# A GRU with an int8 layer behind it, one core: C12 ahead of C21, the inverse scale on ScalarE, the n products first

## The chip, the cores and the metric

The kernel runs on one core of one Trainium2 chip. The metric is the device time of one execution in microseconds, as the median of several runs; three runs of the kernel before the change gave 669.77 us (669.64 to 670.34).

## The reference

A GRU reads 64 sequences (B = 64) of 64 tokens (T = 64) with 512 features (D = 512); its states go, token by token, through a linear layer with int8 weights, and the result is added to the input:

```
for each token t:
    gi = x[t] @ W_ih + b_ih ;  gh = h @ W_hh + b_hh        # 512 -> 1536, gates r, z, n
    r = sigmoid(gi_r + gh_r) ; z = sigmoid(gi_z + gh_z)
    n = tanh(gi_n + r * gh_n)
    h = (1 - z) * n + z * h
# per token, on the states h:
scale = max(max|h|, 1e-7) / 127 ;  q = clip(round(h / scale), -128, 127)
ffn   = float16((q @ weight.T) * scale * w_scale + bias)
out   = x + ffn
```

## The kernel before, in words

**Steps and trips.** The recurrence runs one token after the other: 64 steps. Four steps make a trip (`BODY = 4`, step `s` = 0 to 3), 16 trips in all; two tokens are a pair, on 128 rows. State and gates lie with 64 sequences by two halves of the columns on 128 rows. Each engine has its own program, and semaphores join them.

**One step.** TensorE makes the products of the transposed state with W_hh (`h_products`: 8 of 512 columns at L909 for r and z, 8 of 256 at L916 for n, for which the profile counts 16 each). VectorE adds the input's part to the r and z columns (L817), ScalarE takes the sigmoid (L532), VectorE works on n (L823, L827, L835), ScalarE takes tanh (L538), VectorE multiplies by 1 - z (`omz`, L842) and adds z·h (L845), which gives the new `h`. GpSimd makes `zh` and `omz` (L433, L434). TensorE transposes `h` (L896), ScalarE copies the result into SBUF (`copy_hT`, L505), and the next step's products may start.

**Fill and rest.** While the gates are made, TensorE has other work, written out by hand for each step: the *fill* stands between `h_products` and the transposes of `h` (`wino_fill`), and the *rest* behind the transposes, beside the copy (`wino_rest`). This work is the inputs' part x·W_ih for later tokens, and the int8 layer of earlier pairs (`ffn_products`, 4 matmuls; `transpose_inv`).

**Input products.** Each product is three fp32r matmuls of 512 columns (high·high, low·high, high·low parts). Trips 2 to 13 use a Winograd-Strassen scheme for two pairs at a time: seven products P1 to P7 in place of eight for the r and z columns, and plain products N1, N2 for n. VectorE takes the sums out of PSUM: C11 (`take_c11`), C12 (`take_c12`, needs P3 and the sum v), C21 (`take_c21`, needs P4 and the sum u3), C22, each two instructions at L608, and n by `take_n`, four at L601. `wino_begin` says what VectorE does at the start of each step, ahead of L817:

- s = 0: `make_v`, C21, C12 of the trip before, then `quantize` of a pair (L750 two times, L755, L759)
- s = 1: `take_n` of N2, C22, `scale_acc` (L769)
- s = 2: the sums p1_sum and u2 (L644, L650), `quantize`, u3
- s = 3: `take_n` of N1, C11, `scale_acc`

Of the fills, s = 0 holds the four matmuls of the int8 layer and N2 (12 matmuls), with P1's first half as rest; s = 2 holds the int8 layer, P2 (6) and three of N1's four chunks (9), with the fourth chunk as rest; s = 3 ends with half of P4 as rest.

**The inverse scale.** Behind each step `row_max` finds max|h| and the scale on VectorE. In even steps (s = 0 and 2), right behind L835, `invert` makes the reciprocal of the scales of the pair just finished (L710, 128 numbers) and spreads it over 128 columns (`inv_wide`, L713); TensorE transposes that (`transpose_inv`, L925), mostly in the step after; `quantize` multiplies by it. In the step t = 62 alone, `late_fill` transposes it within the same step.

Of the kernel before, what the change touches and what calls it, by code (L numbers as in the profile page):

```python
# [6 lines left out]
def gru_int8_kernel(nc, x_cols, x, cond, W_ih, W_hh, b_ih, b_hh, weight_t, w_scale, ffn_bias, out):  # L7
# [8 lines left out]
    K = D // P  # L16
# [15 lines left out]
    with ctx:  # L32
# [99 lines left out]
        ffn_consts_loaded, w8_loaded = sem("ffn_consts_loaded"), sem("w8_loaded")  # L132
        zeroed, ident_ready = sem("zeroed"), sem("ident_ready")
        warm_ready, x0_lo_ready = sem("warm_ready"), sem("x0_lo_ready")
        biases_ready, ffn_w_ready = sem("biases_ready"), sem("ffn_w_ready")
        wih_hi_ready, wih_lo_ready = sem("wih_hi_ready"), sem("wih_lo_ready")
        x_loaded = [sem("x_loaded0"), sem("x_loaded1")]
# [344 lines left out]
        @block.scalar  # L482
        def _(act):
            def split_x_hi(p, s, nth=0):

                if is_pair(p):
                    if isinstance(p, int) and p <= PLAIN:
                        wait(act, gi_done[2], p - 1)
                    elif s == 0:
                        act.wait_ge(n1_done, (p - PLAIN) // 2 if isinstance(p, int) else nth)  # L490
                    else:
                        act.wait_ge(n2_done, nth + 1)
                    act.wait_ge(x_loaded[s], 8 * (p - s) + 16 * s)
                    act.activation(x_hi[:, s], x_raw[:, s], ACT.Copy).then_inc(x_hi_ready, 1)  # L494

            def copy_qT(i, bank_):

                act.wait_ge(tail_qT_done, i + 1)
                act.activation(tail_qT[:, i].rearrange("p j n -> p (j n)"), bank_[:, 0:HALF], ACT.Copy, bias=-MAGIC
                               ).then_inc(tail_qT_ready, 1)  # L500

            def copy_hT(t_next, slot):

                act.wait_ge(hT_done, t_next + 1)
                act.activation(hT[:, slot].rearrange("p k b -> p (k b)"), ps_hT[:, 0:2 * P], ACT.Copy  # L505
                               ).then_inc(hT_ready, 1)

            for piece in range(3 * K):
                k, cols = piece // 3, slice((piece % 3) * RZ, (piece % 3 + 1) * RZ)
                if piece in (0, 2):  # L510
                    part = slice(piece, piece + 2)
                    act.wait_ge(x0_loaded[piece // 2], 16)
                    act.activation(x_hi[:, 0, part], x_raw[:, 0, part], ACT.Copy).then_inc(x0_hi_ready, 1)
                act.wait_ge(wih_loaded[piece], 16)
                act.activation(wih_hi[:, k, cols], wih[:, k, cols], ACT.Copy).then_inc(wih_hi_ready, 1)
                if piece == 8:
                    split_x_hi(1, 1)
            copy_hT(0, 0)

            def body(trip):  # L520
                for s in range(BODY):
                    t = BODY * trip + s
                    pair = 2 * trip + s // 2
                    if is_wino(trip) or trip == W_LAST + 1:
                        if s < 2:
                            split_x_hi(2 * trip + 2 + s, s, trip - W_FIRST)
                        if s == 0 and is_wino(trip):
                            for i, count in ((S3, 1), (S1, 2), (S2, 3), (S4, 4)):
                                act.wait_ge(s_ready, 4 * (trip - W_FIRST) + count)
                                act.activation(s_hi[:, i], s_raw[i], ACT.Copy).then_inc(s_hi_ready, 1)  # L530
                    act.wait_ge(rz_pre_ready, t + 1)
                    act.activation(rz[:], ps_rz[:], ACT.Sigmoid).then_inc(rz_ready, 1)  # L532
                    if isinstance(t, int) and t == 0:
                        split_x_hi(2, 0)
                    if is_step(t, T - 1):
                        copy_qT(0, ps_gi[1])
                    act.wait_ge(n_pre_ready, t + 1)
                    act.activation(gate, gate, ACT.Tanh).then_inc(n_ready, 1)  # L538

                    if is_step(t, T - 1):  # L540
                        act.wait_ge(tail_ffn_done, 1)
                        act.activation(tail_acc[:], ps_gi[2][:, 0:HALF], ACT.Copy, scale=tail_scale[:, 0]
                                       ).then_inc(tail_acc_ready, 1)
                        act.wait_ge(tail_x_loaded, 64)
                        act.activation(ps_gi_d[:, HALF:], tail_x[:, 1], ACT.Copy).then_inc(tail_x1_ready, 1)
                        copy_qT(1, ps_hT)
                        act.wait_ge(tail1_y_ready, 1)
                        act.dma_start(out_steps[T - 1, :, HALF:], tail_y[HEADS[1], 1]).then_inc(tail_stored, 16)
                        act.wait_ge(last_y_ready, 1)
                        act.dma_start(out_steps[T - 3], y_tok[B:P, 0]).then_inc(tail_stored, 16)  # L550
                        continue
                    if s % 2 == 0:
                        wait(act, scaled_ready, pair - 1)
                    copy_hT(t + 1, (s + 1) % RING)
                    if isinstance(trip, int) and trip < W_FIRST:
                        if s % 2 == 0 and t > 0:
                            split_x_hi(pair + 2, s // 2)
                        if 1 <= t <= 4:
                            act.wait_ge(t_ready, t)
                            act.activation(t_hi[:, (T3, T1, T2, T4)[t - 1]], t_raw[(T3, T1, T2, T4)[t - 1]], ACT.Copy  # L560
                                           ).then_inc(t_hi_ready, 1)
            steps(act, body)


        @block.vector
        def _(dve):
            dve.memset(warm[:], 1.0).then_inc(warm_ready, 1)
            dve.memset(ones[:], 1.0)
            for piece in range(3 * K):
                k, cols = piece // 3, slice((piece % 3) * RZ, (piece % 3 + 1) * RZ)  # L570
                if piece in (0, 2):
# [92 lines left out]
            def wino_begin(trip, s):  # L664

                nth = trip - W_FIRST
                if s == 0:
                    if after_wino(trip):
                        make_v(nth - 1)
                        take_c21(nth - 1)  # L670
                        take_c12(nth - 1)
                    else:
                        take_gi(PLAIN - 1, 1, 0)
                    quantize(2 * trip - 2, 0, BODY * trip)
                elif s == 1:
                    if not after_wino(trip):
                        take_gi(PLAIN - 1, 1, 1)
                    take_n(ps_gi[2], 1, n2_done, nth + 1, n2_taken)
                    if after_wino(trip):
                        take_c22(nth - 1)  # L680
                    scale_acc(2 * trip - 2, 0)
                elif s == 2:
                    take_p1(nth)
                    make_u2(nth)
                    quantize(2 * trip - 1, 1, BODY * trip + 2)
                    make_u3(nth)
                else:
                    take_n(ps_gi[1], 0, n1_done, nth + 1, n1_taken)
                    take_c11(nth)
                    scale_acc(2 * trip - 1, 1)  # L690
# [15 lines left out]
            def invert(p, ps, rows, u, nth):  # L706

                if is_pair(p):
                    dve.wait_ge(scale_ready, u + 1)
                    dve.reciprocal(inv[rows], scale[rows, ps]).then_inc(inv_ready, 1)  # L710
                    dve.wait_ge(inv_ready, nth + 1)
                    wait(dve, inv_cols_done, nth)
                    dve.tensor_scalar(inv_wide[rows], ones[rows], inv[rows], None, ALU.mult  # L713
                                      ).then_inc(inv_wide_ready, 1)

            def tail_step(i):

# [154 lines left out]
        def _(pe):  # L872
# [239 lines left out]
            def wino_fill(trip, s):  # L1112
# [9 lines left out]
                    p7(trip, 0)  # L1122
                elif s == 2:
                    ffn_products(2 * trip - 1)
                    for c in range(2):
                        p2(trip, c)
                    for c in range(K - 1):
                        n1(trip, c)
                else:
                    transpose_inv(2 * trip)  # L1130
                    for c in range(2):
                        p5(trip, c)
                    for c in range(2):
                        p3(trip, c)
                    p4(trip, 0)

            def wino_rest(trip, s):

                if s == 0:
                    p1(trip, 0)  # L1140
                elif s == 1:
                    p7(trip, 1)
                elif s == 2:
                    n1(trip, K - 1)
                else:
                    p4(trip, 1)

# [115 lines left out]
```

## Time and profile before

| | us |
|---|---|
| median of 3 runs | 669.77 (669.64 to 670.34) |
| profiled execution, its own time | 671.89 |
| span of the profiled execution, first to last instruction | 668.6 |
| TensorE busy (matmuls) | 652.4 (98%) |
| VectorE busy | 518.6 (78%) |
| GpSimd busy | 295.9 (44%) |
| ScalarE busy | 137.2 (21%) |
| mean granted clock of TensorE | 0.999 |

The span is one execution seen by the profiler; its own time stands 3.29 us above it. Matmuls are pipelined and their ends are modelled, so that two that follow each other overlap in the records; the busy share is therefore no measure of waiting, and what counts is the spacing of starts and the idle time ahead of an instruction.

### The profile page before, as it was taken

To read this page: it belongs to the slowest core of one execution; us is meant where nothing else is said; L and a number is where in the kernel's file an instruction comes from. 1 tells how busy PE (TensorE), PEld (TensorE's weight loads), DVE (VectorE), ACT (ScalarE), POOL (GpSimd) and SP (SyncE) were. 2 spreads that over 40 slices of the span, in tenths; PEclk is the share of its full clock that TensorE was granted. 3 is DMA by queue.
4 is the path that set the end of the run, shared out by engine and by line. 5 is a ranking of instruction groups with operands and counts; after the bars stand their busy time and mean duration, and the time that the engine had idled before them with its cause. 6 is when DMAs were issued, how large, how long until landed. Compare 5 with 4: busy or idle time off the path is not lost.

```text
span 668.6 us, 10535 instructions
## 1 busy us (share of the span) xinstructions
PE 652.4 (98%) x3435; PEld 366.0 (55%) x3466; DVE 518.6 (78%) x1126; ACT 137.2 (21%) x295; POOL 295.9 (44%) x353
## 2 busy tenths in 40 slices
PE   7999999999999999999999999999999999999996
PEld 4655655655645555555655645555555655645543
DVE  6666767788787887888788787887888788786776
ACT  5212212121121212112121121212112121111111
POOL 1325646544544635435544544635435544533224
PEclk9999999999999999999999999999999999999999
DMA  8801221020111102011021111102011020121111
GB/s 278 280 1 45 70 60 49 17 64 32 32 47 43 38 29 55 32 39 47 16 63 31 31 47 45 37 28 55 31 39 47 16 63 31 31 64 32 31 33 48
DMA packets 21427, 34.72 MB, mean 52 GB/s; under 512 B 3232, under 2 KB 6688, under 8 KB 21408
## 3 DMA queue, kind: packets, MB, share of 16 engines
q1 hardware_dynamic: 21248, 34.29, 17.4%
q8 instruction: 10, 0.16, 0.1%
q10 hardware_dynamic: 160, 0.20, 0.1%
q14 instruction: 9, 0.07, 0.0%
HBM read 26.08 MB, written 8.39 MB: 52 GB/s over the span
## 4 chain that ended last, share of the span: by engine, by line
PE 78%; DVE 13%; issue 5%; POOL 1%; DMA 1%; SPq 1%; ACT 0%; DVEq 0%; POOLq 0%; ACTq 0%
PE ps_rz L909 27%; PE ps_gi_rz L1012 17%; PE ps_n L916 13%; PE ps_gi_rz L888 4%; DVE gi L608 4%; PE ps_gi_n L1012 3%; PE ps_hT L896 3%; PE ps_gi_d L1012 2%; PE ps_gi_n L888 2%; PE ps_ffn L933 2%; DVE scaled L750 1%; DVE ps_rz L817 1%; PE ps_hT L925 1%; DMA wih<-W_ih 1%; DVE h L845 1%
## 5 line engine op out<-in xcount | busy, mean ns | idle before, releaser
L909 PE MATMUL ps_rz<-whh,hT 128*64 128x512 f32 x1024 | 233.8, 598 | 0.0
L433 POOL TENSOR_TENSOR zh<-rz,h 128x256 f32<-128x256 f32 x64 | 46.9, 732 | 316.2 <-ACT rz L532 316.2
L909 PEld LDWEIGHTS ps_rz<-whh,hT 128*64 128x64 f32 x1024 | 67.7, 136 | 133.2 <-issue 110.4
L916 PE MATMUL ps_n<-whh,hT 128*64 128x256 f32 x1024 | 121.4, 379 | 0.0
L916 PEld LDWEIGHTS ps_n<-whh,hT 128*64 128x64 f32 x1024 | 73.5, 137 | 64.3 <-issue 36.6
L532 ACT ACTIVATE rz<-ps_rz 128x512 f32<-128x512 f32 x64 | 38.2, 597 | 267.9 <-DVE ps_rz L817 267.9
L817 DVE TENSOR_TENSOR ps_rz<-ps_rz,gi 128x512 f32<-128x512 f32 x64 | 44.6, 696 | 45.3 <-PE ps_rz L909 45.3
L608 DVE TENSOR_TENSOR gi<-ps_gi_rz,wih 64x512 f32<-64x512 f32 x72 | 49.5, 688 | 14.4 <-PE ps_gi_rz L1012 13.1
L505 ACT ACTIVATE hT<-ps_hT 128x256 f32<-128x256 f32 x64 | 24.6, 384 | 131.6 <-PE ps_hT L896 131.6
L364 POOL TENSOR_TENSOR x_lo<-x_raw,x_hi 128x512 fp32r<-128x512 f32 x31 | 40.0, 1290 | 23.7 <-ACT x_hi L494 23.7
L538 ACT ACTIVATE ps_n<-ps_n 128x256 f32<-128x256 f32 x64 | 23.6, 368 | 107.5 <-DVE ps_n L835 107.5
L1012 PE MATMUL ps_gi_rz<-wih_hi,x_hi 128*128 128x512 f32 x96 | 43.0, 448 | 0.0
L842 DVE TENSOR_TENSOR ps_n<-ps_n,omz 128x256 f32<-128x256 f32 x64 | 27.4, 427 | 16.2 <-ACT ps_n L538 13.9
L232 POOL TENSOR_TENSOR ffn<-acc_scaled,fbias_row 128x512 f16<-128x512 f32 x30 | 38.8, 1295 | 0.0
L1012 PE MATMUL ps_gi_rz<-wih_lo,x_hi 128*128 128x512 f32 x96 | 37.9, 395 | 0.0
L823 DVE TENSOR_TENSOR ps_n<-ps_n,bias_hh 128x256 f32<-128x256 f32 x64 | 27.7, 433 | 13.0 <-PE ps_n L916 12.1
L1012 PE MATMUL ps_gi_rz<-wih_hi,x_lo 128*128 128x512 f32 x96 | 37.5, 390 | 0.0
L236 POOL TENSOR_TENSOR y_tok<-x_tok,ffn 128x512 f32<-128x512 f32 x30 | 34.9, 1165 | 4.0 <-POOL ffn L232 2.5
L601 DVE TENSOR_TENSOR gi<-ps_gi_rz,bias_rzn 64x256 f32<-64x256 f32 x48 | 20.2, 422 | 20.9 <-PE ps_gi_rz L1012 20.4
L404 POOL TENSOR_TENSOR s_lo<-wih,s_hi 128x256 fp32r<-128x256 f32 x48 | 34.8, 736 | 0.0
L933 PE MATMUL ps_ffn<-ffn_w,q 128*128 128x512 bf16 x93 | 25.1, 379 | 4.8 <-issue 4.8
L827 DVE TENSOR_TENSOR ps_n<-ps_n,rz 128x256 f32<-128x256 f32 x64 | 27.7, 432 | 2.2
(164 smaller groups left out, 1105.5 us busy)
## 6 DMA issues: line engine op xcount, KB each, us to landing
x_raw<-x_cols SPq DMA_DIRECT2D x31, 256.0 KB, 2.6
x_tok<-x SPq DMA_DIRECT2D x62, 128.0 KB, 2.6
out<-y_tok SPq DMA_DIRECT2D x61, 128.0 KB, 2.3
wih<-W_ih SPq DMA_DIRECT2D x12, 256.0 KB, 5.8
whh<-W_hh SPq DMA_DIRECT2D x4, 512.0 KB, 7.9
whh<-W_hh SPq DMA_DIRECT2D x4, 256.0 KB, 9.7
wih<-b_ih SPq DMA_DIRECT2D x2, 256.0 KB, 3.4
wih<-b_hh SPq DMA_DIRECT2D x2, 256.0 KB, 5.3
```

What stands on the lines that cost most here:

```text
L232: eng.tensor_tensor(ffn16[:], acc_scaled[:], fbias_row[:], ALU.add).then_inc(ffn16_ready, 1)
L236: eng.tensor_tensor(y_tok[:, s], x_tok[:, s], ffn16[:], ALU.add).then_inc(y_ready, 1)
L364: pool.tensor_tensor(x_lo[:, s], x_raw[:, s], x_hi[:, s].bitcast(F32), ALU.subtract).then_inc(x_lo_ready, 1)
L433: pool.tensor_tensor(zh[:], rz[:, HALF:RZ], h[:, s % 2], ALU.mult).then_inc(zh_ready, 1)
L532: act.activation(rz[:], ps_rz[:], ACT.Sigmoid).then_inc(rz_ready, 1)
L608: return dve.tensor_tensor(gi[rows, ps, t2, 0:RZ], bank_[tok], addend[tok], ALU.add)
L817: dve.tensor_tensor(ps_rz[:], ps_rz[:], gi[:, ps, t2, 0:RZ], ALU.add).then_inc(rz_pre_ready, 1)
L888: last = pe.matmul(gi_bank(p, i)[:], xs[:, ps, k], ws[:, k, cols], start=(k == 0 and part == 0), stop=(k == K - 1 and part == 2))
L909: last = pe.matmul(ps_rz[half * B:(half + 1) * B, :], hT[:, slot, 2 * j + kh], whh[:, k, half * RZ:(half + 1) * RZ], start=(i == 0), stop= ...
L916: last = pe.matmul(ps_n[half * B:(half + 1) * B, 0:HALF], hT[:, slot, 2 * j + kh], whh[:, k, N0 + half * HALF:N0 + (half + 1) * HALF], sta ...
L933: last = pe.matmul(ps_ffn[:], q[:, 2 * j + kh], ffn_w[:, k], start=(i == 0), stop=(i == K - 1))
L1012: last = pe.matmul(bank_[:], xs, ws, start=(first and part == 0), stop=(final and part == 2))
```

## The change

Three edits. First, at the start of the first step of a trip, VectorE takes C12 in front of C21. Second, `inv_wide` is made by ScalarE, behind its tanh of the same step, as a copy of a tile of ones with the reciprocal as scale; VectorE keeps the reciprocal, which now waits until the `inv_wide` of the pair before was made. `ones` gets a semaphore for the first use. Third, in the third step of a trip all four chunks of N1 stand first in the fill, then half of P2, and the other half of P2 is the rest.

```diff
@@ scalar, in body, behind tanh
                     act.activation(gate, gate, ACT.Tanh).then_inc(n_ready, 1)
+                    if s % 2 == 0 and is_pair(pair - 1):
+                        if isinstance(trip, int) and pair == 1:
+                            act.wait_ge(ones_ready, 1)
+                        act.wait_ge(inv_ready, pair)
+                        wait(act, inv_cols_done, pair - 1)
+                        act.activation(inv_wide[:], ones[:], ACT.Copy, scale=inv[:]).then_inc(inv_wide_ready, 1)
@@ vector
-            dve.memset(ones[:], 1.0)
+            dve.memset(ones[:], 1.0).then_inc(ones_ready, 1)
@@ vector, wino_begin, s == 0
                         make_v(nth - 1)
+                        take_c12(nth - 1)
                         take_c21(nth - 1)
-                        take_c12(nth - 1)
@@ vector, invert
                     dve.wait_ge(scale_ready, u + 1)
+                    wait(dve, inv_wide_ready, nth)
                     dve.reciprocal(inv[rows], scale[rows, ps]).then_inc(inv_ready, 1)
-                    dve.wait_ge(inv_ready, nth + 1)
-                    wait(dve, inv_cols_done, nth)
-                    dve.tensor_scalar(inv_wide[rows], ones[rows], inv[rows], None, ALU.mult
-                                      ).then_inc(inv_wide_ready, 1)
@@ tensor, wino_fill, s == 2
                     ffn_products(2 * trip - 1)
-                    for c in range(2):
-                        p2(trip, c)
-                    for c in range(K - 1):
+                    for c in range(K):
                         n1(trip, c)
+                    p2(trip, 0)
@@ tensor, wino_rest, s == 2
-                    n1(trip, K - 1)
+                    p2(trip, 1)
```

VectorE at the start of the first step of a trip, in the loop. `ps_gi_rz0` is the bank of P4 (C21), `ps_gi_rz1` that of P3 (C12). Before:

```order
L662 TENSOR_TENSOR wih<-ps_gi_n,wih 128x512 [waits u2_step_ready,p5_done]
L608 TENSOR_TENSOR gi<-ps_gi_rz0,wih 64x512 [waits u3_ready,p4_done]
L608 TENSOR_TENSOR gi<-ps_gi_rz0,wih 64x512
L608 TENSOR_TENSOR gi<-ps_gi_rz1,wih 64x512 [waits v_ready,p3_done]
L608 TENSOR_TENSOR gi<-ps_gi_rz1,wih 64x512
```

The same place in the changed kernel, whose line numbers are a few higher:

```order
L669 TENSOR_TENSOR wih<-ps_gi_n,wih 128x512 [waits u2_step_ready,p5_done]
L615 TENSOR_TENSOR gi<-ps_gi_rz1,wih 64x512 [waits v_ready,p3_done]
L615 TENSOR_TENSOR gi<-ps_gi_rz1,wih 64x512
L615 TENSOR_TENSOR gi<-ps_gi_rz0,wih 64x512 [waits u3_ready,p4_done]
L615 TENSOR_TENSOR gi<-ps_gi_rz0,wih 64x512
```

The pair that waits for P4 now stands second.

VectorE at the end of the first step, before:

```order
L835 TENSOR_TENSOR ps_n<-ps_n,gi 128x256 [waits n1_taken,r_hn_ready]
L710 RECIPROCAL inv<-scale 128x1 [waits scale_ready]
L713 TENSOR_SCALAR inv_wide<-ones,inv 128x128 [waits inv_cols_done,inv_ready]
L842 TENSOR_TENSOR ps_n<-ps_n,omz 128x256 [waits omz_ready,n_ready]
L845 TENSOR_TENSOR h<-ps_n,zh 128x256 [waits zh_ready,omz_n_ready]
```

and with the change:

```order
L839 TENSOR_TENSOR ps_n<-ps_n,gi 128x256 [waits n1_taken,r_hn_ready]
L718 RECIPROCAL inv<-scale 128x1 [waits inv_wide_ready,scale_ready]
L846 TENSOR_TENSOR ps_n<-ps_n,omz 128x256 [waits omz_ready,n_ready]
L849 TENSOR_TENSOR h<-ps_n,zh 128x256 [waits zh_ready,omz_n_ready]
```

One instruction of 128 columns is gone between the reciprocal and the product with 1 - z.

ScalarE in the first step of the changed kernel, where `inv_wide` now stands between tanh and the copy of the transposed state:

```order
L533 ACTIVATE rz<-ps_rz 128x512 [waits rz_pre_ready]
L539 ACTIVATE ps_n<-ps_n 128x256 [waits n_pre_ready]
L184 REGISTER_ALU [waits inv_ready]
L545 ACTIVATE inv_wide<-ones,inv 128x128 [waits inv_cols_done]
L505 REGISTER_ALU [waits scaled_ready]
L506 ACTIVATE hT<-ps_hT 128x256 [waits hT_done]
```

Before, the tanh and the copy were neighbours there, with only register work between them.

## Rows read from the trace of the kernel before

**Rows 1.** The page, part 1: busy time, share of the span and instructions of each engine.

```profile
PE 652.4 (98%) x3435; PEld 366.0 (55%) x3466; DVE 518.6 (78%) x1126; ACT 137.2 (21%) x295; POOL 295.9 (44%) x353
```

**Rows 2.** Waits: engine, line, whom it waited for; us in total, times, longest.

```profile
PEld ps_hT L896 <- DVE h L845: 12.2, 33, 0.7
```

**Rows 3.** Windows: from:to, length, busy us and instructions by engine, clock, DMA.

```profile
62.06:71.99 9.93, 9.77 (x53) 5.51 (x53) 6.78 (x17) 2.23 (x5) 1.50 (x3) 1.00 0.57 158
104.28:114.26 9.98, 9.82 (x54) 5.50 (x54) 7.24 (x16) 3.17 (x8) 6.59 (x9) 1.00 0.28 79
144.06:154.37 10.31, 9.99 (x53) 5.43 (x53) 9.74 (x22) 3.36 (x9) 5.72 (x8) 1.00 0.24 68
...
334.75:344.66 9.91, 9.91 (x55) 5.75 (x54) 7.94 (x17) 1.53 (x4) 4.48 (x6) 1.00 0.20 53
545.24:555.55 10.31, 9.99 (x54) 5.44 (x54) 9.75 (x22) 3.45 (x9) 5.64 (x8) 1.00 0.25 70
585.36:595.73 10.37, 9.99 (x54) 5.44 (x54) 9.81 (x22) 1.81 (x5) 4.26 (x6) 1.00 0.35 101
```

**Rows 4.** Timeline, 304.5 to 320.3 us: start, us, engine, line; in brackets the idle time.

```profile
304.54 3.65 PE L909 MATMUL ps_rz<-whh,hT 128*64 128x512 f32 x16
304.65 2.81 DVE L608 TENSOR_TENSOR gi<-ps_gi_rz,wih 64x512 f32<-64x512 f32 x4 [1.06 <-PE ps_gi_rz L1012]
...
309.08 0.69 DVE L817 TENSOR_TENSOR ps_rz<-ps_rz,gi 128x512 f32<-128x512 f32 x1
...
310.55 0.43 DVE L823 TENSOR_TENSOR ps_n<-ps_n,bias_hh 128x256 f32<-128x256 f32 x1
...
311.95 0.37 ACT L538 ACTIVATE ps_n<-ps_n 128x256 f32<-128x256 f32 x1 [1.55 <-DVE ps_n L835]
...
312.15 0.77 DVE L713 TENSOR_SCALAR inv_wide<-ones,inv 128x128 f32<-128x128 f32 x1
...
312.84 0.42 DVE L842 TENSOR_TENSOR ps_n<-ps_n,omz 128x256 f32<-128x256 f32 x1
...
313.00 0.39 PE L1012 MATMUL ps_gi_n<-wih_hi,x_lo 128*128 128x512 f32 x1
...
313.23 0.39 PE L1012 MATMUL ps_gi_n<-wih_lo,x_hi 128*128 128x512 f32 x1
313.30 0.42 DVE L845 TENSOR_TENSOR h<-ps_n,zh 128x256 f32<-128x256 f32 x1
...
313.78 0.44 PE L896 MATMUL ps_hT<-ident,h 128*128 128x128 f32 x2 [0.16 <-DVE h L845]
...
314.25 0.38 ACT L505 ACTIVATE hT<-ps_hT 128x256 f32<-128x256 f32 x1 [1.93 <-PE ps_hT L896]
...
318.55 0.70 DVE L817 TENSOR_TENSOR ps_rz<-ps_rz,gi 128x512 f32<-128x512 f32 x1 [0.96 <-PE ps_rz L909]
...
320.28 0.43 DVE L823 TENSOR_TENSOR ps_n<-ps_n,bias_hh 128x256 f32<-128x256 f32 x1 [0.29 <-PE ps_n L916]
```

**Rows 5.** The timeline of that trip's fourth step, 334.8 to 338.8 us.

```profile
334.86 1.73 DVE L601 TENSOR_TENSOR gi<-ps_gi_rz,bias_rzn 64x256 f32<-64x256 f32 x4 [1.70 <-PE ps_gi_rz L1012]
...
338.71 0.69 DVE L817 TENSOR_TENSOR ps_rz<-ps_rz,gi 128x512 f32<-128x512 f32 x1
```

**Rows 6.** Two lines by themselves: duration in ns, least/median/most, first and last start.

```profile
L713 DVE TENSOR_SCALAR inv_wide<-ones,inv x31: 285/777/1283, 49.2 to 649.0; 128x128 f32<-128x128 f32 x31
...
L542 ACT ACTIVATE wih<-ps_gi_n,tail_scale x1: 474/474/474, 658.4 to 658.4; 128x256 f32<-128x256 f32 x1
```

**Rows 7.** The timeline of the step t = 62, 648.8 to 650.4 us.

```profile
648.83 0.37 ACT L538 ACTIVATE ps_n<-ps_n 128x256 f32<-128x256 f32 x1 [1.80 <-DVE ps_n L835]
...
649.36 0.33 PE L925 MATMUL ps_hT<-ident,inv_wide 128*128 128x128 f32 x1 [0.15 <-DVE inv_wide L713]
...
649.53 0.59 PE L940 MATMUL ps_gi_rz<-warm 128*128 128x512 bf16 x2
...
650.17 0.20 PEld L896 LDWEIGHTS ps_hT<-ident,h 128*128 128x128 f32 x2 [0.54 <-DVE h L845]
```

More of the change, by code:

```diff
@@ L134, in gru_int8_kernel @@
         warm_ready, x0_lo_ready = sem("warm_ready"), sem("x0_lo_ready")
+        ones_ready = sem("ones_ready")
         biases_ready, ffn_w_ready = sem("biases_ready"), sem("ffn_w_ready")
```

## The prediction

> **What bounds the kernel now.** I read the busy shares first. TensorE is busy for 98% of the span [rows 1], and its work is the same in number and shape before and after this change. So the change can only take out TensorE's idle time, and the next view is who makes it wait. By the waits, the transposes of `h` wait for VectorE's last instruction of the step, 33 times and 12.2 us in all [rows 2]. That is the ceiling of what a faster gate chain can bring, and an optimistic one: this wait is counted from the last weight load, while the matmul ahead of it is still running.
>
> Then the length of a step in each place. The first step of a trip takes 10.31 us from trip 3 (144.06) to trip 13 (545.24), eleven times alike, and 10.37 us in trip 14 [rows 3]. A first step in which the state is not late has the same TensorE work (16 and 16 instructions of `h_products`, 4 of the int8 layer, 12 input matmuls, 2 transposes, 3 as rest) and takes 9.93 us in trip 1 and 9.98 in trip 2 [rows 3]. So each of the twelve loses 0.33 to 0.44 us. In the fourth step the busy time of the matmuls fills the whole 9.91 us [rows 3], so nothing waits there.
>
> The timeline of one first step shows why [rows 4]. Step start is 304.54. VectorE sat idle for 1.06 us, waiting for P4, then took C21 and C12 in 2.81 us, then quantized, and reached L817 only at 309.08. In the second step L817 stands at 318.55 with 0.96 us of idle time ahead of it, ended by the r and z products; with that step's start at 314.85 (304.54 plus 10.31) this is 3.70 us into the step. In the first step it is 4.54 us in: 0.84 us late. L823 follows L817 by 1.47 us through `row_max`, here at 6.01. Second, tanh ends at 312.32, but L842 starts at 312.84, because L713 (0.77 us) stands in between: 0.52 us more. On TensorE the last fill matmul starts at 313.23, 0.23 us behind the one before it, so that the transposes could start at 313.46; the state ends at 313.72, and 0.06 us later, at 313.78, they start.
>
> **The change part by part.**
>
> *C12 in front of C21.* Nothing is added or removed; four instructions trade places. v is made ahead of both, P3 ended in the fill of the fourth step, so C12's half of the 2.81 us (1.40 us) fits almost whole into the 1.06 us of idle time plus what follows: C12 runs from about 303.6 to 305.0, then C21, whose P4 was there at 304.65, to 306.4. Everything to L817 moves ahead by about 1.05 us, so L817 again waits for the products, at 3.70. The state comes 0.58 us sooner: L823 is then bound by the n products, as in the second step, where it starts at 320.28 with idle time ahead of it, 5.43 us in [rows 4]. Nothing is queued behind C21 that anyone needs early: P1, which must wait for C21, is the rest of this step, more than 7 us later [rows 4].
>
> *inv_wide to ScalarE.* VectorE loses L713 in 31 steps, of which those in the first steps of trips sit on the chain: L842 moves to the end of tanh, 0.49 us earlier with a gap of 0.03 us. ScalarE gains 31 instructions. Its slot lies between tanh's end at 312.32 and the copy at 314.25, 1.93 us [rows 4]; the copy will come about 0.4 us sooner, so 1.5 us are left. The price is not in the trace. Below: 0.285 us, the least that VectorE took for the same tile. Above: 0.474 us, ScalarE's one copy with a scale from memory, of twice the columns [rows 6]. I take 0.40, nearer to L542, the same kind of operation on the same engine. It fits three times over. The Trainium skill, "ScalarE: Activation LUTs", Rules for kernel authors, says the opposite of this edit: multiplications belong on VectorE, not on ScalarE. By its section What ACT_TABLE_LOAD costs, an estimate is 186 + 93 + 128·0.833 = 386 ns, against 285 ns of L713's least a loss of 0.10 us per pair wherever someone waits for it; by this rule the whole gain would be C12's, and the sum below would keep its 4.5 us and lose 0.15 where I take 0.16. The trace bears the rule out for the least of L713, not for its median of 777 ns [rows 6].
>
> Where does someone wait? Mostly `transpose_inv` stands in the next step, many microseconds later. Only at t = 62 TensorE waits in the same step: the transpose starts at 649.36, when L713 is just done. On ScalarE it starts behind tanh, which ends at 649.20, and ends near 649.64; with the 0.06 us seen above to pass it on, the transpose starts at 649.70, 0.34 us later. Two clock-keeping matmuls follow, and the transposes of `h`, which now wait at 650.17 for the state [rows 7]. Before, 0.17 + 2 · 0.23 = 0.63 us behind the transpose, TensorE could have started them at 649.99; now at 650.33. That costs 0.16 us, once. With 0.285 for the copy it is 0.05, with 0.474 it is 0.24.
>
> *N1 first.* In the third step the same matmuls run in another order. N1 waits for u2; VectorE makes that ahead of `quantize`, and the int8 layer, which needs `quantize`, stands ahead of N1 in the fill. So TensorE never comes to N1 before u2 is there. At the start of the fourth step VectorE no longer waits 1.70 us for N1's last chunk; instead C11 must wait for P2's last matmul, which takes N1's place, while `take_n` runs (1.73 us). L817 of the fourth step, now 3.96 us in (338.71 against 334.75), comes to 3.70 [rows 3, 5]. This is worth nothing: 3.70 + 1.47 and 3.96 + 1.47 both lie before or at the point at which the n products allow L823 (5.43), and the fourth step has no idle matmul time. I cost the edit at 0.
>
> *What is late next.* Either of the first two edits frees the first step by itself: the state is late by about 0.37 us, and they bring 0.58 and 0.49. Both together give no more than one, because TensorE's own work then sets the end. The step after starts from a shorter one: `take_n` of the second step (1.73 us by its twin), C22 (1.40) and `scale_acc` stand ahead of L817 [rows 4, 5]. They start when N2 is done, which against the step's start is up to 0.4 us later than now, out of 0.96 us of reserve. That holds, with 0.5 us.
>
> *Sum.* Eleven first steps go from 10.31 to 9.94 us: 11 × 0.37 = 4.07. Trip 14: 10.37 to 9.94, 0.43. Against it 0.16 at t = 62. Together 4.34 us. From the profiled execution's 671.89 us that gives 667.55; the median of the runs shown is 2.12 us below it, so 669.77 - 4.34 = 665.4 us. With 9.98 for the free step, 3.8 us are saved and the time is 666.0; with 9.93 and the cheap copy, 4.6 us and 665.2.
>
> **The rivals.**
>
> *The stall moves into the second step.* With no pause in the first step, VectorE's queue of the second has 0.5 us less. If N2 or the four `take_n` come later than I think, L817 there passes 3.70 and what was gained is lost in the second step, up to all of it: 669.5. For: VectorE is busy for 9.7 of 10.31 us in the first step [rows 3]. Against: 0.96 us of reserve [rows 4] against about 0.4 needed, and the work removed from VectorE. If half returns, 667.5.
>
> *ScalarE's queue delays the copy of the state (slower).* `inv_wide` stands in front of the copy in 31 even steps. If its wait for the reciprocal, or its own length, reaches beyond 1.5 us in the first steps, each further 0.1 us costs 12 × 0.1 = 1.2 us. To lose the 4.3 us and 1.34 us more (0.2%, about what a measurement of this kernel tells from no change) it would take 5.7 / 12 = 0.47 us beyond, an `inv_wide` of 2.0 us; with 2.1 us the time is 665.4 + 12 × 0.6 = 672.6. For: L713's longest was 1.28 us [rows 6]. Against: L542's 0.474 us for twice the columns is a fourth of 2.0, and VectorE's reciprocal runs beside tanh.
>
> *More than the sum.* If the earlier state also lets TensorE lose less between transposes and products, each of the 64 steps could give some hundredths; 0.02 each would make 664.1. Nothing in the rows asks for it.
>
> **How the numbers follow.** Forecast 665.4: 0.87, its own range 665.0 to 666.2. Stall moves: 0.06, of which about half ends within 0.2%. More than the sum: 0.04. Slower: 0.02. 0.01 for the change doing nothing. The range from 664.6 to 667.2 takes in the bounds of the copy and of the free step, half of the 0.7 us between the slowest and the fastest of the three runs shown, and half of a returned stall. Faster 0.93, same 0.05, slower 0.02.
>
> **What would show it.** In the changed kernel's profile the first step of trips 3 to 14 lasts 9.93 to 9.98 us; the state ends 8.1 us into it (9.18 less 0.58 and 0.49) and the transposes follow the last fill matmul by 0.23 us. L817 stands 3.70 us into all four steps, with idle time ahead of it. The wait of the transposes for `h` falls from 12.2 us by more than half, and most of `take_n`'s 1.70 us of wait in the fourth step is gone. ScalarE has 31 new instructions of 0.4 us. Wrong would be: first steps above 10.1 us, an L817 of the second step with no idle time ahead of it, or the copy of the state waiting for ScalarE rather than for the transposes.

## The result, and the profile after

| | before | changed |
|---|---|---|
| median, 6 runs each | 670.24 us (669.64 to 670.43) | 665.32 us (664.85 to 665.57) |
| span of the profiled execution | 668.6 | 663.1 |
| TensorE busy | 652.4 | 649.5 |
| VectorE busy | 518.6 | 497.7 |
| ScalarE busy | 137.2 | 146.4 |

The ratio is 0.9928, with a 95% interval of 0.9915 to 0.9941: 4.9 us faster, to a time of 665.3 where 665.4 was forecast. Of the 5.6 us between the two spans (668.62 and 663.06) 0.55 is no work of the change: the first products of step 0 start at 22.95 us here and at 23.50 before, behind loads. From there to the end it is 5.0 us.

The windows of the first steps, the counterpart of [rows 3] (trips 2, 3, 13 and 14; columns as there):

```profile
103.73:113.69 9.96, 9.80 (x53) 5.49 (x53) 6.98 (x16) 3.47 (x9) 6.57 (x9) 1.00 0.29 79
143.49:153.43 9.94, 9.78 (x55) 5.52 (x55) 7.78 (x19) 3.63 (x10) 5.47 (x8) 1.00 0.28 82
540.51:550.45 9.94, 9.78 (x54) 5.52 (x54) 8.02 (x19) 3.74 (x10) 5.40 (x8) 1.00 0.30 79
580.21:590.15 9.94, 9.78 (x54) 5.52 (x54) 7.78 (x19) 2.12 (x6) 4.01 (x6) 1.00 0.39 107
```

Trips 3 to 14 went from 10.31 and 10.37 to 9.94 us; trip 2, whose state was not late before, stayed where it was within 0.02 us. The clock column is at full speed, as before. Eleven times 0.37 and once 0.43 are 4.5 of the 5.0 us.

The timeline of the first step of trip 7, the counterpart of [rows 4]:

```profile
301.46 2.81 DVE L615 TENSOR_TENSOR gi<-ps_gi_rz,wih 64x512 f32<-64x512 f32 x4
...
302.31 3.65 PE L913 MATMUL ps_rz<-whh,hT 128*64 128x512 f32 x16
...
305.55 0.43 DVE L763 TENSOR_SCALAR q<-scaled 128x512 bf16<-128x512 f32 x1
...
306.01 0.70 DVE L821 TENSOR_TENSOR ps_rz<-ps_rz,gi 128x512 f32<-128x512 f32 x1
...
309.14 0.37 ACT L539 ACTIVATE ps_n<-ps_n 128x256 f32<-128x256 f32 x1 [1.80 <-DVE ps_n L839]
...
309.42 0.40 ACT L545 ACTIVATE inv_wide<-ones,inv 128x128 f32<-128x128 f32 x1
...
309.54 0.43 DVE L846 TENSOR_TENSOR ps_n<-ps_n,omz 128x256 f32<-128x256 f32 x1 [0.24 <-ACT ps_n L539]
...
310.01 0.42 DVE L849 TENSOR_TENSOR h<-ps_n,zh 128x256 f32<-128x256 f32 x1
...
311.01 0.39 PE L1016 MATMUL ps_gi_n<-wih_lo,x_hi 128*128 128x512 f32 x1
...
311.24 0.38 PE L900 MATMUL ps_hT<-ident,h 128*128 128x128 f32 x2
```

Step start is 302.31. The four takes begin 0.85 us before it, with no idle time ahead of them; before, they began 0.11 us behind it. L821 starts 3.70 us in, where L817 stood at 4.54. The product with 1 - z waits for tanh alone (0.24 us) and starts 0.03 us behind its end. The state ends at 310.43, 8.12 us in; the transposes follow the last fill matmul by 0.23 us, 0.81 us behind the state.

And the waits, to [rows 2] and to the wait of `take_n` in [rows 5]:

```profile
DVE gi L608 <- PE ps_gi_rz L1016: 12.1, 12, 1.0
DVE gi L608 <- PE ps_gi_n L1016: 12.1, 12, 1.0
...
PEld ps_hT L900 <- DVE h L849: 5.2, 21, 0.7
```

The transposes wait 5.2 us in place of 12.2, 21 times in place of 33. `take_n` still waits in the fourth step, 1.0 us in place of 1.70, because the state that releases VectorE there comes sooner too (8.12 us into the third step in place of 9.05); and now also in the second step, for N2. Both end in time: L821 of these steps still waits for the products, 1.26 us in the fourth and 0.57 us in the second.

### The profile page after: what moved, and what is told of

Its sections match the earlier page's. It is cut to its first block, busy times and chain, and to the rows that moved or that the text cites. A ratio compares the mean times of both kernels' runs of the same rounds, so it can differ in the third digit from the quotient of the medians.

```text
span 663.1 us, 10555 instructions
## 1 busy us (share of the span) xinstructions
PE 649.5 (98%) x3435; PEld 367.0 (55%) x3466; DVE 497.7 (75%) x1095; ACT 146.4 (22%) x326; POOL 295.9 (45%) x353
## 4 chain that ended last, share of the span: by engine, by line
PE 95%; issue 1%; POOL 1%; DMA 1%; SPq 1%; DVE 1%; ACT 0%; DVEq 0%; POOLq 0%; ACTq 0%
PE ps_rz L913 34%; PE ps_gi_rz L1016 17%; PE ps_n L920 16%; PE ps_gi_n L1016 8%; PE ps_gi_rz L892 4%; PE ps_ffn L937 4%; PE ps_gi_d L1016 3%; PE ps_gi_n L892 2%; PE ps_hT L900 2%; PE ps_hT L929 1%; DMA wih<-W_ih 1%; PE ps_gi_rz L944 1%; SPq L278 1%; PE ps_ffn L892 0%; PE ps_gi_d L892 0%
## 5 line engine op out<-in xcount | busy, mean ns | idle before, releaser
L821 DVE TENSOR_TENSOR ps_rz<-ps_rz,gi 128x512 f32<-128x512 f32 x64 | 44.8, 700 | 56.8 <-PE ps_rz L913 56.6
L608 DVE TENSOR_TENSOR gi<-ps_gi_n,bias_rzn 64x256 f32<-64x256 f32 x52 | 22.0, 422 | 12.6 <-PE ps_gi_n L1016 12.1
```

What stands on the lines that cost most here:

```text
L608: last = dve.tensor_tensor(gi[rows, ps, t2, RZ:], bank_[t2 * B:(t2 + 1) * B, half * HALF:(half + 1) * HALF], bias_rzn[rows, RZ:], ALU.add)
L821: dve.tensor_tensor(ps_rz[:], ps_rz[:], gi[:, ps, t2, 0:RZ], ALU.add).then_inc(rz_pre_ready, 1)
```

## The experiments

Each is an edit of the kernel before or of the changed kernel; the times of the kernel before, taken beside them on the same chip, are 670.1 to 670.4 us.

**C12 in front of C21 alone** (on the kernel before):

```diff
+                        take_c12(nth - 1)
                         take_c21(nth - 1)
-                        take_c12(nth - 1)
```

> Of the three edits only C12 in front of C21. Theory (the first step was late by 0.37 us, and either edit alone brings more than that): the state ends 8.6 us into the first step (9.18 less 0.58), the transposes follow the last fill matmul by 0.23 us without a wait, first steps last 9.94 us, and the whole gain is there: 4.5 to 4.9 us below the kernel before, about 665.4. Rival (the edits add up): the gain is shared as 0.58 to 0.49, so about 2.6 us here, 667.6, with first steps of 10.1 us.

Measured: 665.37 us, ratio 0.9928 (0.9914 to 0.9941). The timeline of the first step of trip 7 in this run, which starts at 302.58:

```profile
306.28 0.70 DVE L817 TENSOR_TENSOR ps_rz<-ps_rz,gi 128x512 f32<-128x512 f32 x1
...
309.41 0.37 ACT L538 ACTIVATE ps_n<-ps_n 128x256 f32<-128x256 f32 x1 [1.80 <-DVE ps_n L835]
...
309.61 0.53 DVE L713 TENSOR_SCALAR inv_wide<-ones,inv 128x128 f32<-128x128 f32 x1
...
310.06 0.42 DVE L842 TENSOR_TENSOR ps_n<-ps_n,omz 128x256 f32<-128x256 f32 x1
310.51 0.42 DVE L845 TENSOR_TENSOR h<-ps_n,zh 128x256 f32<-128x256 f32 x1
...
311.51 0.38 PE L896 MATMUL ps_hT<-ident,h 128*128 128x128 f32 x2
```

L713 still stands between tanh and L842, and costs nothing: the state ends at 310.93, 0.58 us ahead of the transposes. The whole gain is there.

**inv_wide on ScalarE alone** (on the kernel before: the hunks of ScalarE, of `ones` and of `invert`):

> Only inv_wide on ScalarE. Theory: L817 stays 0.84 us late in the first step, but the state ends at 8.69 us (9.18 less 0.49) and the transposes could start at 8.75, before the fill ends at 8.92: first steps of 9.94 us and the whole gain, 665.4. Rival (the edits add up): 2.2 us, 668.0, first steps of 10.14 us.

Measured: 665.32 us, ratio 0.9927 (0.9913 to 0.9940). The same place, step start 302.15:

```profile
306.69 0.69 DVE L821 TENSOR_TENSOR ps_rz<-ps_rz,gi 128x512 f32<-128x512 f32 x1
...
309.97 0.43 DVE L846 TENSOR_TENSOR ps_n<-ps_n,omz 128x256 f32<-128x256 f32 x1 [0.24 <-ACT ps_n L539]
310.44 0.42 DVE L849 TENSOR_TENSOR h<-ps_n,zh 128x256 f32<-128x256 f32 x1
...
311.07 0.38 PE L900 MATMUL ps_hT<-ident,h 128*128 128x128 f32 x2
```

Here VectorE is as late at L821 as before, 4.54 us in, and the state ends at 310.86, 0.21 us ahead of the transposes. Again the whole gain. Edits of 4.7 and 4.8 us make 4.9 us together: the rival that they add up is out, and so is the reading that the whole gain is C12's.

**The n products first, alone** (on the kernel before: the two hunks of TensorE):

> Only the n products first in the third step. Theory: nothing, 670.2 and within 0.2% of the kernel before; first steps still 10.31 us; VectorE's wait ahead of take_n in the fourth step falls from 1.70 us to about 0.4 and its L817 comes to 3.70 us. Rival: the changed kernel's third step is 0.02 us shorter than before (10.62 against 10.64); if that is this edit's, it shows here as 10.62 and 0.25 us over the run.

Measured: 670.10 us, ratio 0.9995 (0.9986 to 1.0004). First steps last 10.32 us; the wait of `take_n` for N1 has left the list of waits, and L817 of the fourth step comes to 3.70 us from 3.96. The edit does what it says and is worth nothing. The third steps of trips 3 to 13 stay at 10.64 us, so it doesn't explain the 10.62 of the changed kernel either.

**How large is the reserve?** Into the first step of trips 2 to 13 of the changed kernel go instructions of VectorE that only take time, two or four:

```diff
+        late = sb("late", [P, 2])
...
+                    if s == 0 and is_wino(trip):
+                        for i in range(2):
+                            dve.tensor_reduce(late[:, i:i + 1], h[:, 0], AXIS_X, ALU.max, apply_absolute_value=True)
                     dve.wait_ge(n_ready, t + 1)
                     dve.wait_ge(omz_ready, t + 1)
```

> The changed kernel with two more instructions of VectorE ahead of the product with 1 - z in the first step of trips 2 to 13 (a row maximum of the old state, 0.41 us each, written to a tile nobody reads). Theory (a reserve of 0.81 us now lies between state and transposes): the state is late by 0.5 to 0.75 us and nothing happens, 665.3 as the changed kernel. Rival (the state still sets the end of the first step): 12 times 0.5 to 0.7 us, 671 to 674.

> The changed kernel with four of those instructions in place of two. Theory: the state is late by 1.4 to 1.65 us, of which 0.81 - 0.06 is covered, so that each of 12 first steps grows by 0.7 to 0.9 us: 8 to 11 us above the changed kernel, 673.5 to 676. Rival (the state sets the end all along): 12 times 1.5, 683.

Measured: 668.49 us (ratio 0.9976, 0.9966 to 0.9987) and 670.67 (1.0010, 1.0001 to 1.0019). Neither theory nor rival: with two instructions the state was 0.31 us late, the transposes still followed the fill by 0.23 us, and yet the kernel lost 3.2 us. It lost most of them in steps where nothing was added: the third step of trip 1 is the first row here, of the changed kernel, and the second, of the one with two instructions.

```profile
82.03:91.96 9.93, 9.77 (x53) 5.51 (x54) 6.55 (x16) 1.80 (x5) 1.64 (x3) 1.00 0.31 93
```

```profile
82.60:92.58 9.98, 9.82 (x54) 5.53 (x54) 6.55 (x16) 1.80 (x5) 1.53 (x3) 1.00 0.34 90
```

What else had changed was the place of the tiles: `late` was allocated between `ones` and the operands of the input products and so, if the tiles lie in the order of their allocation, moved all behind it by 8 or 16 bytes per partition; the trace has no addresses. So three runs more: the same two with `late` as the last tile, and one with an unused tile of 8 bytes in the old place and no instruction.

> As late2, but the 8 bytes per partition that the two extra instructions write are allocated behind all other tiles in place of between the constants and the operands of the input products. In late2 no state was late (the transposes followed the fill by 0.23 us), yet every fill was 0.05 to 0.08 us longer, in trip 1 too, where nothing was added. Theory (the 8 bytes moved the tiles behind them, and the matmuls that read those took some ns more): fills are back to the changed kernel's, first steps 9.94 us, 665.3. Rival (the extra VectorE work itself slows TensorE): 668.4 as in late2.

> As late4, with the tile behind all others. Theory: the state ends at 9.08 us as in late4, the transposes wait until 9.14 in place of 8.93, and 12 first steps grow by 0.21 us: 2.5 us above the changed kernel, 667.8. Rival (extra VectorE work slows TensorE): 670.6 as in late4.

> The changed kernel with nothing but a tile of 8 bytes per partition, used by nobody, allocated where late2 had its own. Theory (the place of the tiles alone costs it): 668.4, third steps of 10.70 us in place of 10.62. Rival: 665.3.

Measured: two instructions 665.03 us (0.9916, 0.9899 to 0.9932), four 668.48 (0.9968, 0.9956 to 0.9981), the unused tile 668.42 (0.9970, 0.9961 to 0.9980). The unused tile alone costs 3.1 us, so the place of the tiles was the cause, and the reserve is now measured clean: a state 0.31 us later costs nothing. With four, in the first step of trip 8, which starts at 343.86:

```profile
350.69 0.37 ACT L540 ACTIVATE ps_n<-ps_n 128x256 f32<-128x256 f32 x1 [1.80 <-DVE ps_n L840]
...
350.77 1.38 DVE L847 TENSOR_REDUCE late<-h 128x1 f32<-128x256 f32 x4
...
352.07 0.42 DVE L850 TENSOR_TENSOR ps_n<-ps_n,omz 128x256 f32<-128x256 f32 x1
352.52 0.42 DVE L853 TENSOR_TENSOR h<-ps_n,zh 128x256 f32<-128x256 f32 x1
...
353.00 0.44 PE L904 MATMUL ps_hT<-ident,h 128*128 128x128 f32 x2
```

The four took 1.38 us, partly beside tanh, so that the state came 0.96 us later (9.08 against 8.12 us in), not 1.4 to 1.65. The transposes waited for it, at 9.14 in place of 8.93, and the first steps grew to 10.21 us: 0.27 each, 12 times 3.2 us, which is the 3.16 measured. So the state has about 0.75 us to spare, an estimate from the 0.81 us less the 0.06 us that passing it on takes; the two runs lie on either side of it. In size the expectation was off by 0.06 us a step: behind a wait the transposes take longer (0.44 us in the record in place of 0.38).

Is it an alignment within 64 bytes that counts? One more run with a larger unused tile:

> As shift8, with an unused tile of 64 bytes per partition in place of 8. If what costs time is that the tiles behind it no longer begin at a multiple of 64 bytes or less, this is back at 665.3 with third steps of 10.62 us; if any move of these tiles costs it, it stays near 668.4.

Measured: 668.92 us (0.9978, 0.9968 to 0.9987). A move by 64 bytes costs as much. The rows show which work grew. Durations of one line's matmuls by operands, changed kernel:

```profile
L1016 PE MATMUL ps_gi_rz<-t_lo,s_hi 128*128 128x512 f32 x24 | 9.3, 389 | 0.0
L1016 PE MATMUL ps_gi_rz<-wih_hi,s_hi 128*128 128x512 f32 x24 | 9.3, 389 | 0.0
...
L1016 PE MATMUL ps_gi_rz<-wih_lo,s_hi 128*128 128x512 f32 x24 | 9.3, 389 | 0.0
```

With the unused tile of 8 bytes, and then of 64:

```profile
L1017 PE MATMUL ps_gi_rz<-wih_lo,s_hi 128*128 128x512 f32 x24 | 9.5, 396 | 0.0
...
L1017 PE MATMUL ps_gi_rz<-wih_hi,s_hi 128*128 128x512 f32 x24 | 9.5, 395 | 0.0
...
L1017 PE MATMUL ps_gi_rz<-t_lo,s_hi 128*128 128x512 f32 x24 | 9.4, 390 | 0.0
```

```profile
L1017 PE MATMUL ps_gi_rz<-t_lo,s_hi 128*128 128x512 f32 x24 | 9.5, 395 | 0.0
...
L1017 PE MATMUL ps_gi_rz<-wih_hi,s_hi 128*128 128x512 f32 x24 | 9.5, 395 | 0.0
...
L1017 PE MATMUL ps_gi_rz<-wih_lo,s_hi 128*128 128x512 f32 x24 | 9.5, 394 | 0.0
```

About 6 ns of 389 on one fp32r matmul, but not on all. Summed over the trace from each matmul's start to the next one's, the products with `wih_hi` and `wih_lo` take 2.9 of the 3.0 us more that the 8 bytes cost, and those with `t_hi` and `t_lo` 0.2; with 64 bytes it is 3.0 and 0.7 of 3.5. Yet `wih_hi` and `wih_lo` are allocated ahead of the unused tile; what stands behind it, as `t_hi` and `t_lo` do, is the parts of x and s by which they are multiplied. Which of the moved tiles does it, and what about its place, stays open.

**Can the reserve be spent?** Behind the transposes of every step the trace shows a gap: with three matmuls as rest, the last starts at 510.42 and the next step's first at 510.75, 0.33 us later where input matmuls follow each other by 0.23. The waits lay it to the copy of the state. If so, a fourth matmul as rest would fill it, at the price of transposes 0.23 us sooner, for which there now is room:

```diff
                     for c in range(K):
                         n1(trip, c)
-                    p2(trip, 0)
+                    p2(trip, 0, (0, 1))
...
-                    p2(trip, 1)
+                    p2(trip, 0, (2,))
+                    p2(trip, 1)
```

and alike for N2 and P4.

> The changed kernel with one matmul of the fill moved behind the transposes in the first, third and fourth step of a Winograd trip (and in the first of trip 14), so that the rest has four input matmuls in place of three. It uses the reserve that the change left: the transposes start 0.23 us sooner. Theory (each step loses some 0.09 us between the rest's last matmul and the next step's first, which waits for the copy of the state): 37 steps times 0.09 us, 3.3 us below the changed kernel, 662.0; these steps last 9.85, 10.53 and 9.81 us. Rival (that gap is the start of a weight load that nothing shortens): 665.3, steps as they were.

Measured: 666.38 us (0.9944, 0.9931 to 0.9958), 1.1 us slower than the changed kernel. The theory fell. The matmuls around the end of the first step of trip 12:

```profile
510.74 0.38 PE L900 MATMUL ps_hT<-ident,h 128*128 128x128 f32 x2
510.88 0.47 PE L1018 MATMUL ps_gi_n<-wih_lo,x_hi 128*128 128x512 f32 x1
511.19 0.39 PE L1018 MATMUL ps_gi_rz<-wih_hi,x_hi 128*128 128x512 f32 x1
511.42 0.40 PE L1018 MATMUL ps_gi_rz<-wih_hi,x_lo 128*128 128x512 f32 x1
511.65 0.40 PE L1018 MATMUL ps_gi_rz<-wih_lo,x_hi 128*128 128x512 f32 x1
511.98 1.08 PE L913 MATMUL ps_rz<-whh,hT 128*64 128x512 f32 x4
```

From the last matmul of the rest to the next step it is again 0.33 us, although the copy was there 0.2 us sooner against that matmul. So the copy doesn't set the gap. It stands where one kind of product passes to the other, and the idle time that the waits put to the copy's account is not lost by it. First steps last 9.98 us, 0.03 to 0.04 more than without; where these hundredths come from was not tried.

**GpSimd's biases at another place.** In the step t = 7, before and after, the product with 1 - z waits 2.3 us for `omz`, because GpSimd adds biases when that is due, and the state comes 1.8 us late (9.95 us into the step in place of 8.12).

> The same, and GpSimd adds the biases of the Winograd sums in the first step of trip 2 in place of the third of trip 1, where they hold up the product with 1 - z in the fourth. Theory: the step t = 7 goes from 11.77 to 11.34 us, 0.4 us once: 661.6. Rival: the biases then hold up the sums of trip 2's third step, and that step grows by as much or more.

Measured: 665.47 us (0.9932, 0.9918 to 0.9945), 0.9 us below the run without this edit. Then on the changed kernel itself:

```diff
                         split_t_lo(T4, 3)
-                        add_tok_biases()
...
                     split_s_lo(S2, 4 * nth + 4)
+                    if isinstance(trip, int) and trip == W_FIRST:
+                        add_tok_biases()
```

> The changed kernel, and GpSimd adds the biases of the Winograd sums in the first step of trip 2 in place of the third of trip 1 (the part of rest4_tok that gained). Theory: the step t = 7 goes from 11.77 to 11.29 us as it did there, 664.8. Rival: what rest4_tok gained against rest4 came from elsewhere, 665.3.

Measured: 664.50 us, ratio to the kernel before 0.9910 (0.9894 to 0.9927). The step t = 7, first of the changed kernel, then of this one:

```profile
91.96:103.73 11.77, 11.50 (x61) 6.80 (x60) 7.74 (x18) 2.24 (x5) 11.16 (x10) 1.00 0.09 25
```

```profile
92.20:103.49 11.29, 11.29 (x61) 6.88 (x60) 8.12 (x19) 2.63 (x7) 9.47 (x10) 1.00 0.18 49
```

0.48 us is shown by the trace, and no other step grew by more than 0.02 us; the other 0.3 of the medians' difference is within what runs differ by. Its median is the lowest here.

## Why the prediction was right

**The first step was late by 0.37 us, twelve times.** As forecast: 10.31 to 9.94, and 10.37 to 9.94. The free step's length was read from steps of the same work in which the state was early, and that reading held to 0.01 us. That the time was met within 0.1 us is partly luck: the gain was 0.58 us larger than the sum, and the kernel before, over six runs, 0.47 us slower than the three from which the time was worked out; the two nearly cancel.

**Either edit is enough, and both give no more than one.** This was the step of the prediction that the profile of the change alone could not show. The two single runs do: 665.37 and 665.32 us against 665.32 with both.

**C12 in front.** Foreseen was L817 at 3.70 us, and it came there. What I had added, idle time ahead of it in all four steps, is wrong for the first: L763 ends at 305.98 and L821 starts at 306.01, so that VectorE arrives just in time. Of trips 3 to 14 only the first and the last wait, 0.27 us. The takes came 0.96 us sooner, not 1.05: the first of them starts 0.10 us behind the end of `make_v`, for which the sum had no term.

**inv_wide on ScalarE.** The estimate was 0.40 us, the instruction takes 0.393 in the median. What L713 cost on VectorE is seen better now: before, it ended at 312.92 [rows 4], and alone with C12 at 310.14. On GpSimd x_lo ran until 312.84 and 310.06, by these rows of the two runs:

```profile
311.55 1.29 POOL L364 TENSOR_TENSOR x_lo<-x_raw,x_hi 128x512 fp32r<-128x512 f32 x1
```

```profile
308.76 1.30 POOL L364 TENSOR_TENSOR x_lo<-x_raw,x_hi 128x512 fp32r<-128x512 f32 x1
```

L713 took 0.53 us there and 0.77 before, for the same 128 columns; it began 0.2 us behind tanh's start in both, and ended 0.08 us behind GpSimd's instruction in both. So C12 alone brought the state 0.83 us sooner (8.35 us into the step in place of 9.18) and not 0.58; 0.24 of it is L713's.

The trace of the kernel before has L713 31 times. Six times, at t = 2, 4, 6, 58, 60 and 62, no instruction of GpSimd runs beside it, and it takes 0.29 us, as in this row:

```profile
649.02 0.28 DVE L713 TENSOR_SCALAR inv_wide<-ones,inv 128x128 f32<-128x128 f32 x1
```

The other 25 times it takes 0.77 to 1.28 us and ends 0.08 or 0.09 us behind the instruction of GpSimd that ran when it began. So the wait for GpSimd is shown; what the two share is not. The Trainium skill, "SBUF — State Buffer", Who interferes with whom, has a rule that fits: in some modes of VectorE, which `tensor_scalar` can enter, it needs a pair of ports that it shares with GpSimd; whoever issues first has the pair for the whole instruction, and the other waits. The trace agrees in the times above; no run here shows the ports themselves.

**The price at t = 62 was mis-sized.** I took 0.16 us there, "the transpose starts at 649.70, 0.34 us later"; it costs nothing. The rows of the changed kernel to [rows 7]:

```profile
643.26 0.37 ACT L539 ACTIVATE ps_n<-ps_n 128x256 f32<-128x256 f32 x1 [1.80 <-DVE ps_n L839]
643.54 0.39 ACT L545 ACTIVATE inv_wide<-ones,inv 128x128 f32<-128x128 f32 x1
...
643.99 0.33 PE L929 MATMUL ps_hT<-ident,inv_wide 128*128 128x128 f32 x1 [0.34 <-ACT inv_wide L545]
...
644.13 0.42 DVE L849 TENSOR_TENSOR h<-ps_n,zh 128x256 f32<-128x256 f32 x1
644.15 0.59 PE L944 MATMUL ps_gi_rz<-warm 128*128 128x512 bf16 x2
...
644.61 0.20 PEld L900 LDWEIGHTS ps_hT<-ident,h 128*128 128x128 f32 x2 [0.35 <-DVE h L849]
```

ScalarE began `inv_wide` 0.09 us before tanh ended, where I had put 0.04 us behind it, and the transpose came 0.36 us behind tanh's end, not 0.50. The transposes of the state still start 0.06 us behind the state, as before. The Trainium skill, "ScalarE: Activation LUTs", What ACT_TABLE_LOAD costs, states that ACTIVATEs in a row overlap by about 93 ns; the trace agrees, and reading that sentence would have mended the term.

**The sum** was 4.34 us against 5.0 in the trace and 4.92 in the medians. With 0 at t = 62 it is 4.50. By the starts of the steps in the two traces, unrounded, the first steps of trips 3 to 14 gave 4.6 us. The rest lies in hundredths of the steps between: the third steps of trips 4 to 13 are 0.03 us shorter, 0.3 us in all, and the second steps of the Winograd trips 0.01, 0.1 us in all. That is a small part of what the rival "more than the sum" put at 0.02 us a step. No single edit brought back the third steps in its run, and their cause stays open.

**N1 first** was costed at 0, and is. What it does to `take_n` was wrong in size: most of the 1.70 us of wait was to go, and 1.0 us stayed. N1 came sooner as foreseen, and without the other edits the wait is gone; but with `inv_wide` off VectorE the state of the third step comes 0.93 us sooner as well, and VectorE waits again. That costs nothing, since L821 there waits for the products all the same. **The rivals:** the second step kept 0.57 us of idle time ahead of its L821, where 0.5 was foreseen, so nothing moved there; ScalarE's copy of the state waits for the transposes alone, 1.84 us in the first step.

## What to carry to other kernels

Where an engine that sets the end waits for a chain by 0.37 us, the first 0.37 us taken from that chain are the whole gain, whichever edit brings them; measure the lateness at the waiting engine, by a step of the same work that does not wait, and don't add up savings along the chain. What is saved beyond is reserve, and the trace says how much: here a state 0.31 us later cost nothing and one 0.96 us later cost 0.27 a step. And when an experiment adds a tile, allocate it behind the others, or the move of the tiles is measured along with it.

## What was not expected of the hardware

An unused tile of 8 bytes per partition, allocated ahead of the operands of the input products, cost 3.1 us of 665 (shift8), and one of 64 bytes 3.6: fp32r matmuls of `wih_hi` and `wih_lo`, of 512 columns, took 394 to 396 ns in place of 389 (with `s_hi` as the other operand). The same instruction of VectorE took 0.29 us alone and 0.53 to 1.28 us where one of GpSimd ran when it began (L713, kernel before and C12 alone). And the idle time ahead of a weight load that the waits lay to a semaphore need not be lost: with the copy of the state there sooner, the passage from 512-column input matmuls to the products with W_hh took 0.33 us as before.
